# Straight code in place of four loops, router products in plain fp32, and thirteen unread matmuls left out

**Profiler page.** How to read it: one execution, slowest core, us unless ns; L and a number is a source line. 1 busy time by engine, 2 the same in 40 slices (tenths; PEclk the granted TensorE clock), 3 DMA queues, 4 the chain that set the end, 5 groups by cost and what they waited for, 6 DMA issues and landing times.

```text
span 707.9 us, 14208 instructions
## 1 busy us (share of the span) xinstructions
PE 671.8 (95%) x4033; PEld 570.5 (81%) x4033; DVE 557.9 (79%) x1795; ACT 384.2 (54%) x1278; POOL 268.1 (38%) x395
## 2 busy tenths in 40 slices
PE   7999988999999999999999999999999999999986
PEld 5987976888888888887888888888888888887764
DVE  5467255888888888888888888888888888898775
ACT  2776345565655556464637465645556464646331
POOL 5743551334242434252423334242434252433322
PEclk7578597999999999999999999999999999999999
DMA  8631220000101010100000010101010100000000
GB/s 262 207 92 45 75 56 30 1 28 1 37 9 35 7 35 7 35 7 21 21 15 28 0 35 7 35 7 35 7 35 7 35 7 17 26 16 28 17 7 31
DMA packets 24985, 24.95 MB, mean 35 GB/s; under 512 B 2928, under 2 KB 22656, under 8 KB 24960
## 3 DMA queue, kind: packets, MB, share of 16 engines
q1 hardware_dynamic: 24960, 24.65, 11.8%
HBM read 19.84 MB, written 4.80 MB: 35 GB/s over the span
## 4 chain that ended last, share of the span: by engine, by line
PE 55%; DVE 23%; issue 8%; ACT 6%; POOL 2%; SPq 2%; DMA 2%; DVEq 1%; POOLq 0%; ACTq 0%
PE ps L651 15%; PE ps L652 14%; PE ps L653 14%; PE ps L897 3%; DVE prod L2172 3%; DVE both L2159 3%; DVE qT_l L2040 2%; PE ps L881 2%; DVE take L2129 2%; PE ps L767 1%; PE ps L701 1%; ACT kT_h L1404 1%; DVE pT_l L2076 1%; DVE oT_l L2081 1%; POOL rs L535 1%
## 5 line engine op out<-in xcount | busy, mean ns | idle before, releaser
L651 PE MATMUL ps<-wgu_h,fh 128*128 128x512 f32 x320 | 134.5, 420 | 0.0
L652 PE MATMUL ps<-wgu_l,fh 128*128 128x512 f32 x320 | 126.8, 396 | 0.0
L653 PE MATMUL ps<-wgu_h,fl 128*128 128x512 f32 x320 | 126.8, 396 | 0.0
L1417 ACT ACTIVATE probs<-ps,nmax 128x130 f32<-128x130 f32 x256 | 91.4, 373 | 50.2 <-DVE nmax L2046 50.1
L1458 ACT ACTIVATE both<-ps 128x256 f32<-128x256 f32 x160 | 58.5, 383 | 51.4 <-PE ps L653 51.3
L2172 DVE SCALAR_TENSOR_TENSOR prod<-both,w,ps 128x128 f32<-128x128 f32 x256 | 77.6, 345 | 9.7
L546 POOL TENSOR_TENSOR both<-both,prod 128x256 f32<-128x256 f32 x64 | 47.2, 738 | 96.2 <-DVE prod L2172 95.2
L519 POOL TENSOR_TENSOR pp<-probs,rinv 128x24 f32<-128x24 f32 x64 | 14.4, 246 | 154.9 <-DVE rinv L2052 154.9
L653 PEld LDWEIGHTS ps<-wgu_h,fl 128*128 128x128 f32 x320 | 60.4, 189 | 14.6
L2159 DVE SCALAR_TENSOR_TENSOR both<-both,ps 128x256 f32<-128x256 f32 x160 | 66.2, 414 | 6.5 <-ACT both L1458 6.5
L651 PEld LDWEIGHTS ps<-wgu_h,fh 128*128 128x128 f32 x320 | 60.8, 190 | 8.4 <-DVE prod L2172 0.3
(11 more groups left out here) (332 smaller groups left out, 1923.4 us busy)
## 6 DMA issues: line engine op xcount, KB each, us to landing
x<-in_L_attn_x_dram SPq DMA_DIRECT2D x8, 512.0 KB, 7.4
out_dram<-x SPq DMA_DIRECT2D x32, 128.0 KB, 1.8
gate_a<-gates SPq DMA_DIRECT2D x16, 128.0 KB, 3.7
gate_f<-gates SPq DMA_DIRECT2D x16, 128.0 KB, 3.1
upd<-vw SPq DMA_DIRECT2D x16, 96.0 KB
both<-in_L_attn_Wo_dram SPq DMA_DIRECT2D x4, 256.0 KB, 3.8
both<-in_L_ffn_w_gate_dram SPq DMA_DIRECT2D x2, 512.0 KB, 3.8
both<-in_L_ffn_w_up_dram SPq DMA_DIRECT2D x2, 512.0 KB, 3.9
```

The costliest lines, as they stand in the source:

```text
L651: pe.matmul(out_, lh, rh, start=start, stop=False, **kw)
L652: pe.matmul(out_, lh, rl, start=False, stop=False, **kw)
L653: return pe.matmul(out_, ll, rh, start=False, stop=stop, **kw)
L1417: ins = act.activation(probs[:, h, :], ps[:, A0 + g % 3, NK * s:NK * s + NK], ACT.Exp, bias=nmax[:, h:h + 1], accum_out=psums[:, h:h + 1])
```

**Old kernel.**

- median of three runs: 714.98 us
- the profiled execution's own time, and its span: 709.71 us, 707.9 us
- PE busy: 671.8 us (95%)
- DVE busy: 557.9 us (79%)
- ACT, POOL busy: 384.2 us (54%), 268.1 us (38%)
- chain that ended last: PE 55%, DVE 23%, issue 8%, ACT 6%
- instructions: 14208
- instruction queues q8, q14: 12 packets, 0.20 MB; 13 packets, 0.11 MB
- granted PE clock by slices of 17.7 us, tenths of full speed: 7 5 7 8 5 9 7, then 9 throughout
- DMA busy by the same slices, tenths: 8 6 3 1 2 2, then 0 or 1

**Task.**

```python
mod = (silu(c) @ wmod).reshape(16, 6, 1, 256)
h = layernorm(x) * (1 + ca) + sa
x = x + ga * attention(h)            # 16 heads, 4 kv heads; the first 128 keys pooled to 2, the last 128 kept
h = layernorm(x) * (1 + cb) + sb     # xt: 4096 rows of 256
probs = softmax(xt @ w_router)       # 256 x 128: the product that the change touches
topk_p, topk_idx = top_k(probs, 4)
topk_w = topk_p / (sum(topk_p) + 1e-8)
basis = silu(xt @ w_gate) * (xt @ w_up)            # 8 bases of 128
mixed = einsum(mix[topk_idx], basis)               # mix: 128 experts x 8 bases
out = einsum(mixed @ w_down, topk_w * expert_scale) + silu(xt @ sg) * (xt @ su) @ sd
x = x + gb * out
```

**Modification.** The router weights are no longer split into two fp32r parts: they are loaded into an fp32 tile, and the logits are made by two fp32 matmuls from the unsplit features instead of six fp32r ones from split parts; they wait for `f_hf` (the features) instead of `f_lo` (their low part). The thirteen `keep_busy(1)` between the first features are gone; the ten and three ahead of them stay. The loop over batches 3 to 14 on PE, ACT, DVE and POOL becomes straight code; SyncE keeps its own loop.

```diff
-        wr_h = sb("wr_h", [P, 2, NE], F32R)
-        wr_l = sb("wr_l", [P, 2, NE], F32R)
+        wr = sb("wr", [P, 2, NE])
...
             if name == "rd":
-                return [(stg[:, 0:256].rearrange("p (h n) -> p h n", h=2), wr_h[:], wr_l[:]),
-                        (stg[:, 256:1024].rearrange("p (k n) -> p k n", k=3), wd_h[:], wd_l[:])]
+                return [(stg[:, 256:1024].rearrange("p (k n) -> p k n", k=3), wd_h[:], wd_l[:])]
...
-                    sp.dma_start(stg[:, 0:256].rearrange("p (h n) -> p h n", h=2), d_rows(w_router)).then_inc(s, 16)
+                    sp.dma_start(wr[:], d_rows(w_router)).then_inc(s, 16)
...
             def f_logits(n, u):
-                pe.wait_ge(S["f_lo"], n + 1)
+                pe.wait_ge(S["f_hf"], n + 1)
...
-                    ins = mm3(ps[:, FM, 256:384], fh[u][:, h, :], fl[u][:, h, :], wr_h[:, h, :], wr_l[:, h, :],
-                              h == 0, h == 1)
+                    ins = pe.matmul(ps[:, FM, 256:384], hf2[:, h, :], wr[:, h, :], start=h == 0, stop=h == 1)
...
                 first_features(0)
-                keep_busy(1)
                 first_features(1)
-                keep_busy(1)
...
-            with pe.Fori(3, B - 1) as b:
+            for b in range(3, B - 1):
                 body(b, True, True)
```

More of the change, by code:

```diff
@@ L640, in _ @@
             body(2, True, True)
-            with gp.Fori(3, B - 1) as b:
+            for b in range(3, B - 1):
                 body(b, True, True)
@@ L1711, in _ @@
             body(2, True, True)
-            with act.Fori(3, B - 1) as b:
+            for b in range(3, B - 1):
                 body(b, True, True)
@@ L2484, in _ @@
             body(2, True, True)
-            with ve.Fori(3, B - 1) as b:
+            for b in range(3, B - 1):
                 body(b, True, True)
```

**Predicted.** In the batches PE was taken as nearly full, alternating with DVE on the chain of waits; the opening as a PE, ACT and DMA mix. 714.98 us less 3.5 gave about 711.5 us, range 705 to 719.

**Effect.** Run time went down by 3.4%.

The changed kernel took 688.44 us, the median of four runs (685.34 to 691.86), against 714.38 us (706.67 to 717.17) before: ratio 0.966, interval 0.957 to 0.974. Every run here spreads by 1 to 2% on either side of the change, so the traces of one execution each are compared too: spans of 707.9 and 685.5 us, 22.5 us apart before rounding.

What follows compares the result with a forecast made beforehand.

Steps and rivals of the forecast that it cites:

- the loops: Batches 3 to 14 as straight code: the loop costs nothing that shows, since batch 2 was straight already; term 0.
- Router products: Two fp32 matmuls for six fp32r ones: 0.22 us less a tile, about 5 us, DVE taking back some 2; term -3 us.
- Unread matmuls: Opening, thirteen removed: each 0.43 us of PE, but ACT's wait for a load of x swallows the gain; term -0.5 us.
- The way to the other side: Opening: less PE work delays the clock's rise some 8 us, costing 8 us, 719.5 us; slower by over 0.5%: 0.15.

**Why the prediction was wrong.**

The forecast was 711.5 us, faster; the kernel took 688.4 us. The direction held, the size did not, and most of the miss, some 14 of 23 us, is one term, set to zero: the loops. Another 4 us lie in batch 1, where the clock was higher.

**Main cause: the loops on DVE and POOL.** With the four loops alone written out the kernel took 698.4 us against 713.05 us, and a body of the batches (one pass, from the start of one batch's output projection on PE to the next) 36.85 us against 38.01 us; the whole change has 36.58 us. The loop's instructions that work out semaphore values and addresses are in no busy time, but they stand in DVE's way where it is on the chain of waits: the same work from the reciprocal to the first maximum of the scores took 4.78 us in the loop and 4.18 us straight, and 0.62 us of a body went with DVE's loop alone. The other 0.5 us went with POOL's: only with that one straight too did DVE's copy of the four largest logits, behind which DVE makes the operand that the output projection waits for, take 0.39 us and not 0.87 to 1.00 us, until POOL's next addition ended. Why POOL's loop decides that stays open. With both straight a body took 36.86 us. With PE's loop alone straight, nothing (37.98 us): PE waited for DVE instead.

**The step that failed.** The prediction said of the straight code that the loop costs nothing that shows, since batch 2 was straight before already and the same reduction on DVE came at 142.86 us in batch 2 and at 332.98 us in batch 7, five bodies of 38.02 us. But that reduction stands 4.3 us into batch 2's body and 5.7 us into a looped one, so the first of the five distances ran through the rest of the straight body and the head of the first looped one, and took in just the register work that it was to rule out. It was 38.08 us; with the four loops straight it was 36.92 us. The head of a looped body also holds an update of the output (two instructions, 0.9 us) that batch 2 doesn't have. Timeline of DVE before, the first instruction of batch 2's body, the copy at its end, the first instruction of batch 3's, and the reduction in batch 3:

```profile
138.59 0.16 DVE L1810 TENSOR_SCALAR mod_a<-modT 128x4 f32<-128x4 f32 x1
...
173.11 0.98 DVE L2129 COPY take<-top 128x4 f32<-128x4 f32 x1
...
175.22 0.17 DVE L1810 TENSOR_SCALAR mod_a<-modT 128x4 f32 x1
...
180.94 0.42 DVE L2046 TENSOR_REDUCE nmax<-ps 128x2 f32<-128x260 f32 x1
```

From first instruction to first instruction the straight body took 36.63 us, 1.4 us under a looped one. Not all of that is the loop: with the four loops straight batch 2's body took 36.09 us and the next ones 36.85 us, so 0.76 us of it is work that batch 2 doesn't have, and 0.62 us the loop on DVE. POOL's part can't be read from batch 2 at all, since the copy at its end was held too. By the output projection's start the straight body took 37.19 us. The page's 8% of "issue" on the chain, 57 us, was a second sign, and was not followed.

**Router products.** The prediction had 0.22 us saved for each tile; it is 0.26 and 0.25 us for the two of a body (0.80 us in place of 1.06 us from the transposes to the next expert product). That this comes close is in part luck: the four passes took 0.37 us and not 0.48 us, but the step from the transposes to the first of them grew from 0.36 to 0.43 us. It had part of that taken back, and was right: of some 0.50 us a body 0.23 us were left with the loops, where PE waited 0.2 us longer for DVE at the output projection, and 0.27 us without. The term was -3 us; the twelve bodies give -2.8 to -3.2 us.

**Unread matmuls.** The term was -0.5 us; without them the kernel took 711.0 us against 713.05 us, ratio 0.999, with an interval from 0.995 to 1.003, which is no measurable difference, and putting them back into the changed kernel left it at 688.1 us. The reason given, that a load of x swallows what is won ahead of it, was not tested by itself.

**The way to the other side**, a clock that rises later, at a price of 8 us, did not come: the changed kernel passed from 1.2 to 2.4 GHz at 46 us, as before, with a mean granted clock of 0.82 against 0.81 from 36 to 54 us. (Its own sum was off there: 8 us at half speed hold 4 us of work at full speed, so they cost 4 us and not 8 us; and its 719.5 us lay outside the range given.) From 100 to 140 us the changed kernel had a mean granted clock of 1.00 against 0.87. Batch 1, which lies there, was 4.2 us shorter in the trace, which the prediction had nothing for, and what raised the clock is open. With 17.1 us from the twelve bodies, 0.8 us from batch 2, 0.8 us from the opening and -0.4 us from the end these 4.2 us make the 22.5 us between the traces; the 25.9 us between the medians hold some spread of the runs.

**What to carry to other kernels.**

Register work of a hardware loop is in no engine's busy time; look for it as short idle times between instructions of the engine that sets the pace, and as "issue" on the chain, and write out the loops of that engine first, and then of the engine that holds it up: here DVE's gave 0.62 us a body and POOL's beside it 0.52 us, PE's alone nothing, and PE's and ACT's beside those two nothing. To price a loop against a straight copy of its body, measure from the first instruction of one body to the first of the next, on each engine, and see that both copies do the same work: here 0.76 us of 1.4 us was work that the straight one didn't have, and its end was already held as in the loop. Where the early part of a kernel varies by more than the effect, as by 9 us here between two traces, compare the steady bodies of the traces and not the medians.

**What the runs showed of the hardware.**

- A DVE copy of 128x4 elements took 0.17 us alone, 0.39 us where one instruction of POOL was in progress, and 0.87 to 1.00 us where it was let in only behind POOL's next one. At this place, in every body, which of these it was depended on whether POOL's own code was a loop. Elsewhere it took as long in straight code too: 0.87 us in the changed kernel at 114.12 us.
- Register instructions took 64 ns (fused) and 40 ns (plain) each on DVE in the trace of the kernel before, by their medians. The branch of DVE's loop took 56 ns, at 326.51 us, while two instructions of the old pass (`v_l` and `ppT`) were still to run; the first one of the next pass started at 327.28 us, 0.03 us after `ppT` ended. The jump itself cost nothing that shows there.
- Two fp32 matmuls of 128 columns go as four records in 0.37 us up to the next matmul's start (331.31 to 331.68); six fp32r matmuls of the same shape took 0.70 us (343.38 to 344.08), and 0.61 us at the other tile of a body (323.75 to 324.36).
